# Sampled maxima of an attention kernel: two query blocks in one matmul, with the sampled keys in two corners of a tile

## The chip, the cores and the metric

The kernel runs on one core of a Trainium2 chip. The metric is the device time of one execution in microseconds; lower is better. The core's engines run side by side, each through its own list of instructions: TensorE (PE in the profile, its weight loads PEld), VectorE (DVE), ScalarE (ACT), GpSimd (POOL), and SyncE (SP), which here only issues DMAs. They wait for one another by semaphores.

## What is computed

One transformer layer over x of 4 x 2048 tokens and 256 features, in float32. After a layer norm come an attention of 16 heads with 16 features each and a small mixture of experts; both are added to x. The part that matters, of the reference:

```python
q_hel = einsum('bshd,hed->bshe', qh, Whel) + bhel        # 64 features per head
qn = l2norm over pairs, then "scrambled"; kn likewise
helical = einsum('bhpsc,bhptc->bhst', qn, kn) / p
dot = einsum('bshd,bthd->bhst', qh, kh) / sqrt(hd)
attn = softmax(0.5 * dot + 0.5 * helical)
out = einsum('bhst,bthd->bshd', attn, vh)
```

## The kernel before

There are three stages: `tokens` (layer norm, projections, experts; about 640 us), `attention` (about 3150 us) and `project`. The change is in `attention`, which goes through 64 heads (4 batches x 16), two per turn of a loop (`pair`), with s = 0 or 1 as the buffer of the head at hand.

**Scores and exponentials.** A head has 16 tiles of 128 keys, in two groups g of eight. A tile has two halves of 1024 queries; in a group, k = 0 to 15 counts the halves. For each k TensorE does four float32r matmuls of 512 columns (`score`, L854): two over 128 rows of `rows_a`, two over 114 rows of `rows_b`, into one of three double banks of PSUM (`BUF[k]` = k mod 3). ScalarE takes the exponential of the 1024 columns (`exp`, L806) into `probs`. Score k may start when exponential k - 3 is done. Behind the 16 scores of a group TensorE weighs the values (`weigh`, L866: 64 matmuls for eight tiles).

**The shift.** A softmax subtracts something near the row's maximum. This kernel takes each query's maximum over 128 sampled keys, 8 out of each 128, by the plain dot product (`maxima`, L899), and puts minus that value in two extra rows of the queries' tile, for the next head. The dot product runs over 48 rows: high part, low part, high part of the 16 features (so that products of split numbers come out in near float32 accuracy). Sixteen query blocks of 128 are the weights, one after the other, the sampled keys the moving operand: sixteen matmuls of 128 x 128, in two parts of eight. They stand in group 0 of head n, for head n + 1, between the scores and `weigh`. Their results go into the double banks 1 and 2 (`SPARE`), so part 0 waits for exponential 13 (the last of bank 1 in this group) and part 1 for exponential 14. VectorE reduces each part (`take_maxima`, L1018), takes `best` (L1023); at the end of group 1 TensorE turns it by a matmul with the identity (`turn_maxima`, L907) and VectorE splits it (L1030, L1032).

**The helical features.** `q_src` and `k_src` hold, for even and odd queries (the halves of a row, 1024 each), the same three copies of the 16 features, 48 rows for each parity, and two rows of ones for the bias: 98 rows. `helical` (L881) multiplies them with `hel_w`, eight times per head, 512 columns each. VectorE takes each result out of PSUM (L965) and normalises; ScalarE helps with a logarithm (L812) and an exponential (L817), called `prepare`, behind the sixteen exponentials of each group. SyncE places the features in `rows_a` and `rows_b` (L732).

**Loads.** At the start of head n SyncE loads the plain rows of head n + 1 into `rows_b` (L722), then the sources of head n + 2: the query source once the query helicals of head n + 1 are done, the key source once its key helicals are.

Of the kernel before, what the change touches and what calls it, by code (L numbers as in the profile page):

```python
# [7 lines left out]
F32 = mybir.dt.float32  # L8
# [22 lines left out]
GROWS = 6 * D + 2  # L31
# [589 lines left out]
def attention(nc, a, every_key):  # L621

    run = "again_" if every_key else ""
    with ExitStack() as ctx:
# [8 lines left out]
        src = [sb(f"{w}_src", [GROWS, HALF], F32R) for w in "qk"]  # L633
# [26 lines left out]
        const_ready, hel_w_in = sem("att_const_ready"), sem("hel_w_in")  # L660
        src_in, rows_in = [sem("q_src_in"), sem("k_src_in")], [sem("rows_in0"), sem("rows_in1")]
# [29 lines left out]
        O_STEPS = 4  # L691

        with nc.Block() as block:

            @block.sync
            def _(sp):
                def load_src(n, w):

                    rows = (a["QS"], a["KS"])[w][bass.ds(n, 1)]
                    for parity in range(2):  # L700
                        r, at = 3 * D * parity, parity * HALF
                        sp.dma_start(src[w][r:r + 2 * D, :].bitcast(F32),
                                     rows.rearrange("o a d t -> (o a d) t")[:, at:at + HALF]).then_inc(src_in[w], 16)
                        sp.dma_start(src[w][r + 2 * D:r + 3 * D, :].bitcast(F32),
                                     rows[:, 0].rearrange("o d t -> (o d) t")[:, at:at + HALF]).then_inc(src_in[w], 16)
# [42 lines left out]
                load_src(0, Q)  # L748
                load_src(0, K)
# [4 lines left out]
                load_src(1, Q)  # L754
                load_src(1, K)
# [5 lines left out]
                def pair(i, first, last):  # L761
                    for s in range(2):
# [5 lines left out]
                        if not last:  # L768
                            sp.wait_ge(hel_ready, (n + 1) * NHEL + NHEL // 2)
                            load_src(n + 2, Q)  # L770
                        if not last:
                            sp.wait_ge(v_ones_ready, n + 1)
                            load_v(n + 2, s)
                            sp.wait_ge(hel_ready, (n + 2) * NHEL)
                            load_src(n + 2, K)
                            load_hel_w(n + 2)
# [15 lines left out]
            @block.gpsimd  # L792
            def _(pool):
                pool.memset(size[:, :], 0.0)
                pool.memset(ones_col[:, :], 1.0)
                pool.memset(log_shift[:, :], LOG_SHIFT).then_inc(const_ready, 1)

            @block.scalar
            def _(act):
# [22 lines left out]

                prepare(0, Q)
# [21 lines left out]
            def _(pe):  # L845
# [24 lines left out]
                def helical(h, e):  # L870
                    w, chunk, mine = HELICAL[e]
                    if chunk == mine == 0:
                        pe.wait_ge(src_in[w], (h + 1) * SRC_IN)
                        if w == Q:
                            pe.wait_ge(hel_w_in, (h + 1) * 16)
                            if every_key:
                                wait(pe, max_taken, h * MAX_PARTS)
                        else:
                            wait(pe, shift_done, h)
                    wait(pe, hel_out, h * NHEL + e)  # L880
                    pe.matmul(ps_h, hel_w[:, mine, :], src[w][:, chunk * 512:(chunk + 1) * 512], start=True, stop=True).then_inc(hel_ready, 1)  # L881

                def maxima(h, s, uses, part):

                    if part == 0:
                        pe.wait_ge(rows_in[s], uses * ROWS_IN)
                        if every_key:
                            pe.wait_ge(hel_out, (h + 1) * NHEL)
                    q, k = rows_b[Q][s][HX:HX + 3 * D, :], rows_b[K][s][HX:HX + 3 * D, :]
                    if every_key:  # L890
                        blk, grp = part // KEY_GROUPS, part % KEY_GROUPS
# [17 lines left out]
                for e in range(NHEL):  # L909
                    helical(0, e)  # L910
# [4 lines left out]
                for e in range(NHEL // 2):  # L915
                    helical(1, e)
                pe.wait_ge(max_taken, MAX_PARTS)

                def pair(i, first, last):
                    for s in range(2):  # L920
                        n = i * 2 + s
                        more = not (last and s == 1)
                        for g in range(NG):
# [3 lines left out]
                            for k in range(HALVES):  # L927
# [3 lines left out]
                                if more and g == 0 and k % 2 and k < NHEL:  # L931
                                    helical(n + 1, NHEL // 2 + k // 2)
                                if not last and g == 1 and k % 2 and k < NHEL:
                                    helical(n + 2, k // 2)
# [17 lines left out]
            def _(dve):  # L952
                for w in BOTH:
                    dve.memset(src[w][6 * D:GROWS, :].bitcast(F32), 1.0)
# [54 lines left out]
                def take_maxima(h, part):  # L1009
# [5 lines left out]
                    else:  # L1015
                        half = TB // 2
                        dve.wait_ge(max_ready, h * MAX_PARTS + part + 1)
                        dve.tensor_reduce(row_max[:, 0, part * half:(part + 1) * half],  # L1018
                                          ps_s[:, SPARE[part], :].rearrange("p (r t) -> p r t", r=half), AX.X, ALU.max).then_inc(max_taken, 1)
# [270 lines left out]
```

## Time and profile before

| | |
|---|---|
| median of 3 timed runs | 3914.12 us (3910.41 to 3915.77) |
| the profiled execution | 3905.92 us, its span 3904.1 us |
| granted TensorE clock, mean | 0.986 |
| TensorE busy | 3759.5 us, 96% of the span |
| weight loads | 2699.3 us, 69% |
| VectorE | 2823.8 us, 72% |
| ScalarE | 2575.6 us, 66% |
| DMA | 465.28 MB, mean 119 GB/s |

Times without a unit are microseconds. A span goes from the first to the last instruction. Weight loads run beside matmuls, so PE and PEld are not to be added. Matmuls overlap in the engine: one of 512 columns is shown as 0.40 us long while the next starts 0.23 us after it. To see what a matmul costs in a row of its kind, take the distance of starts.

### The profile page before, as it was taken

What the parts mean: (1) busy time and instruction counts of PE and PEld (TensorE: products, weight loads), DVE (VectorE), ACT (ScalarE), POOL (GpSimd) and SP (SyncE); (2) the same over time, 40 slices, a digit from 0 to 9 for tenths busy, and PEclk for the clock granted to TensorE, in tenths of its full rate; (3) what the DMA queues carried; (4) which work ended last, traced back from release to release, by engine and by line L of the source; (5) the groups of instructions that cost most, each with busy time, mean ns of one, the idle gap of its engine ahead of it and who ended that gap; (6) DMA issues with size and microseconds to landing.
All of it is one profiled execution on the core that took longest, in us unless ns stands there. A gap on an engine that the chain in (4) does not pass through costs nothing. (4 is left out here: it accounts for less than half of the span.)

```text
span 3904.1 us, 62883 instructions
## 1 busy us (share of the span) xinstructions
PE 3759.5 (96%) x21986; PEld 2699.3 (69%) x21986; DVE 2823.8 (72%) x3688; ACT 2575.6 (66%) x2790; POOL 110.2 (3%) x61
## 2 busy tenths in 40 slices
PE   7999996799999999999999999999999999999986
PEld 6888885566666666666666666666666666666655
DVE  7776765777777777777777777777777777777732
ACT  4454442577777777777777777777777777777750
POOL 1211110000000000000000000000000000000000
PEclk9999997899999999999999999999999999999998
DMA  6645443545444544445555555454454555555418
GB/s 213 197 144 162 145 152 89 119 108 107 107 107 107 107 107 107 107 108 109 110 110 110 110 109 108 107 107 107 107 107 107 110 110 110 109 108 109 106 42 261
DMA packets 289742, 465.28 MB, mean 119 GB/s; under 512 B 66516, under 2 KB 155378, under 8 KB 279290
## 3 DMA queue, kind: packets, MB, share of 16 engines
q1 hardware_dynamic: 281210, 455.79, 50.0%
q10 hardware_dynamic: 8448, 8.39, 0.6%
q8 instruction: 50, 0.82, 0.1%
q14 instruction: 34, 0.28, 0.0%
HBM read 179.49 MB, written 82.18 MB: 67 GB/s over the span
## 5 line engine op out<-in xcount | busy, mean ns | idle before, releaser
L806 ACT ACTIVATE sb_probs<-ps_attention 128x1024 f32<-128x1024 f32 x2048 | 1970.6, 1028 | 800.4 <-PE ps_attention L854 730.6
L854 PE MATMUL ps_attention<-sb_qa,sb_ka 128*128 128x512 f32 x4096 | 1302.7, 399 | 5.9 <-DMA sb_qb<-sb_shift_lo 5.9
L854 PE MATMUL ps_attention<-sb_qb,sb_kb 114*128 114x512 f32 x4096 | 1289.4, 396 | 0.0
L854 PEld LDWEIGHTS ps_attention<-sb_qa,sb_ka 128*128 128x128 f32 x4096 | 767.0, 190 | 281.9 <-issue 112.8
L866 PE MATMUL ps_attention<-sb_probs,sb_v_ones 128*32 128x512 f32 x8192 | 916.2, 593 | 0.0
L854 PEld LDWEIGHTS ps_attention<-sb_qb,sb_kb 114*128 114x128 f32 x4096 | 776.2, 189 | 180.9
L866 PEld LDWEIGHTS ps_attention<-sb_probs,sb_v_ones 128*32 128x32 f32 x8192 | 355.0, 110 | 450.6 <-issue 271.8
L965 DVE COPY sb_q_own<-ps_attention 128x512 f32<-128x512 f32 x128 | 88.0, 688 | 249.7 <-PE ps_attention L881 249.7
L1071 DVE RECIPROCAL sb_o_sum<-sb_o_sum 128x512 f32<-128x512 f32 x64 | 214.6, 3353 | 2.2
L284 ACT ACTIVATE sb_hid<-ps_tokens,sb_b_sb 128x512 f32<-128x512 f32 x144 | 99.3, 690 | 112.5 <-PE ps_tokens L348 109.8
L348 PE MATMUL ps_tokens<-sb_xt_hi,sb_w_hi 128*128 128x512 f32 x416 | 166.7, 401 | 5.5 <-DVE sb_xt_lo L463 2.4
L1018 DVE TENSOR_REDUCE sb_row_max<-ps_attention 128x8 f32<-128x1024 f32 x128 | 150.8, 1220 | 22.3 <-PE ps_attention L899 22.3
L348 PE MATMUL ps_tokens<-sb_xt_lo,sb_w_hi 128*128 128x512 f32 x416 | 164.9, 396 | 0.0
L348 PE MATMUL ps_tokens<-sb_xt_hi,sb_w_lo 128*128 128x512 f32 x416 | 164.8, 396 | 0.0
L373 PE MATMUL ps_tokens<-sb_w_hi,sb_hid_hi 128*128 128x256 f32 x576 | 163.6, 284 | 0.0
L377 PE MATMUL ps_tokens<-sb_w_hi,sb_hid_lo 128*128 128x256 f32 x576 | 162.8, 283 | 0.8 <-DVE sb_hid_lo L501 0.8
L374 PE MATMUL ps_tokens<-sb_w_lo,sb_hid_hi 128*128 128x256 f32 x576 | 162.5, 282 | 0.0
L1030 DVE TENSOR_SCALAR sb_shift_hi<-ps_attention 16x128 fp32r<-16x128 f32 x64 | 17.8, 279 | 185.1 <-PE ps_attention L907 185.1
L965 DVE COPY sb_q_mate<-ps_attention 128x512 f32<-128x512 f32 x128 | 88.5, 692 | 85.7 <-PE ps_attention L881 85.7
L1058 DVE COPY sb_o_sb<-ps_attention 128x512 f32<-128x512 f32 x64 | 44.3, 692 | 141.4 <-PE ps_attention L866 141.4
L881 PE MATMUL ps_attention<-sb_q_src,sb_hel_w 98*128 98x512 f32 x256 | 104.6, 408 | 40.9 <-DMA sb_q_src<-QS 15.9
L899 PEld LDWEIGHTS ps_attention<-sb_kb,sb_qb 48*128 48x128 f32 x1024 | 120.5, 190 | 23.5 <-issue 23.5
(132 smaller groups left out, 4288.5 us busy)
## 6 DMA issues: line engine op xcount, KB each, us to landing
sb_ka<-sb_k_high SPq DMA_DIRECT2D x256, 256.0 KB, 4.3
sb_gate_b<-GS SPq DMA_DIRECT2D x32, 1024.0 KB, 6.3
sb_qa<-sb_q_high SPq DMA_DIRECT2D x128, 256.0 KB, 3.6
sb_qa<-sb_q_low SPq DMA_DIRECT2D x128, 256.0 KB, 4.7
sb_qb<-sb_q_high SPq DMA_DIRECT2D x128, 256.0 KB, 5.3
sb_kb<-sb_k_low SPq DMA_DIRECT2D x128, 256.0 KB, 5.3
sb_q_src<-QS SPq DMA_DIRECT2D x128, 128.0 KB, 5.5
sb_k_src<-KS SPq DMA_DIRECT2D x128, 128.0 KB, 2.5
```

Source lines behind the costliest of these rows:

```text
L348: mm = pe.matmul(out, lhs[l](c), rhs[r](c), start=(k == 0), stop=(k == len(terms) - 1))
L373: pe.matmul(out, hid_hi[:, e, s * P:(s + 1) * P], w2_hi[:, e, :], start=False, stop=False)
L374: pe.matmul(out, hid_hi[:, e, s * P:(s + 1) * P], w2_lo[:, e, :], start=False, stop=False)
L377: mm = pe.matmul(out, hid_lo[:, e, s * P:(s + 1) * P], w2_hi[:, e, :], start=False, stop=(e == NX - 1))
L806: act.activation(probs[:, tb % GROUP, half * HALF:(half + 1) * HALF], ps_s[:, BUF[k], :], ACT.Exp, scale=0.125).then_inc(exp_done, 1)
L854: mm = pe.matmul(ps_s[:, BUF[k], c * 512:(c + 1) * 512], rows[K][s][0:depth, tb * P:(tb + 1) * P], rows[Q][s][0:depth, at:at + 512], start ...
L866: mm = pe.matmul(ps_o[32 * c:32 * c + 32, :], v_ones[:, s, V_SLOT[tb], :], probs[:, tb % GROUP, c * 512:(c + 1) * 512], start=(tb == 0), s ...
L881: pe.matmul(ps_h, hel_w[:, mine, :], src[w][:, chunk * 512:(chunk + 1) * 512], start=True, stop=True).then_inc(hel_ready, 1)
L899: mm = pe.matmul(ps_s[:, SPARE[part], r * P:(r + 1) * P], q[:, blk * P:(blk + 1) * P], sample, start=True, stop=True)
L965: dve.tensor_copy(dst[:, :].rearrange("p (q i) -> p q i", q=2)[:, :, chunk * 256:(chunk + 1) * 256], ps_h.rearrange("p (i q) -> p q i", q= ...
L1018: dve.tensor_reduce(row_max[:, 0, part * half:(part + 1) * half], ps_s[:, SPARE[part], :].rearrange("p (r t) -> p r t", r=half), AX.X, ALU ...
L1071: dve.reciprocal(o_sum[:, :], o_sum[:, :]).then_inc(o_step, 1)
```

## The change

Query columns of `q_src` already hold even queries in rows 0 to 47 and odd queries in other rows. The second set now begins at row 64 (`PAR_ROW`), the ones fill rows 48 to 63, and the tile has 112 rows. `q_src` now has two buffers, since the maxima read it later than the helicals did. A new tile `k_sample` (112 x 256) holds the 128 sampled keys twice: rows 0 to 47 with columns 0 to 127, and rows 64 to 111 with columns 128 to 255; all else is zero. A matmul of a 128-column block of `q_src` with all of `k_sample` gives in its left half the products of 128 even queries, in its right half those of 128 odd ones. Eight matmuls of 256 columns stand where sixteen of 128 stood, over 112 rows instead of 48. ScalarE fills the two corners by two copies (`sample`), after exponential 9 of group 0 (`SAMPLE_AT`), and before that waits for the rows of the next head. TensorE waits for `sample_ready` instead of `rows_in`.

```diff
-GROWS = 6 * D + 2
+PAR_ROW = 4 * D
+GROWS = PAR_ROW + 3 * D
...
-        src = [sb(f"{w}_src", [GROWS, HALF], F32R) for w in "qk"]
+        q_src = [sb(f"q_src{s}", [GROWS, HALF], F32R) for s in range(2)]
+        k_src = sb("k_src", [GROWS, HALF], F32R)
+        k_sample = None if every_key else sb("k_sample", [GROWS, 2 * P], F32R)
...
+        SAMPLE_AT = 9
...
-                            sp.wait_ge(hel_ready, (n + 1) * NHEL + NHEL // 2)
-                            load_src(n + 2, Q)
+                            sp.wait_ge(max_ready, (n + 1) * MAX_PARTS)
+                            load_src(n + 2, Q, s)
...
+                def sample(h, s, uses):
+                    act.wait_ge(rows_in[s], uses * ROWS_IN)
+                    wait(act, max_ready, h * MAX_PARTS)
+                    keys = rows_b[K][s][HX:HX + 3 * D, :].rearrange("r (b t) -> r b t", b=TB)[:, :, 0:P // TB]
+                    for parity in range(2):
+                        r = PAR_ROW * parity
+                        last = act.activation(k_sample[r:r + 3 * D, parity * P:(parity + 1) * P].rearrange("r (b t) -> r b t", b=TB),
+                                              keys.bitcast(F32), ACT.Copy)
+                    last.then_inc(sample_ready, 1)
...
                                 exp(n, g, k)
+                                if g == 0 and k == SAMPLE_AT and not every_key and not (last and s == 1):
+                                    sample(n + 1, 1 - s, i + 1 + s)
...
-                        sample = k.rearrange("r (b t) -> r b t", b=TB)[:, :, 0:P // TB]
-                        for r in range(TB // 2):
-                            blk = part * (TB // 2) + r
-                            mm = pe.matmul(ps_s[:, SPARE[part], r * P:(r + 1) * P], q[:, blk * P:(blk + 1) * P], sample,
-                                           start=True, stop=True)
+                        for r in range(TB // 4):
+                            blk = part * (TB // 4) + r
+                            mm = pe.matmul(ps_s[:, SPARE[part], r * 2 * P:(r + 1) * 2 * P], q_src[s][:, blk * P:(blk + 1) * P],
+                                           k_sample[:, :], start=True, stop=True)
...
-                for w in BOTH:
-                    dve.memset(src[w][6 * D:GROWS, :].bitcast(F32), 1.0)
+                for src in (*q_src, k_src):
+                    dve.memset(src[2 * D:PAR_ROW, :].bitcast(F32), 1.0)
...
-                          ps_s[:, SPARE[part], :].rearrange("p (r t) -> p r t", r=half), AX.X, ALU.max).then_inc(max_taken, 1)
+                          ps_s[:, SPARE[part], :].rearrange("p (r q t) -> p r q t", q=2, t=P), AX.X, ALU.max).then_inc(max_taken, 1)
```

TensorE's list in the loop, at the end of group 0 of a head: the last score, the maxima of the next head, the start of weighing. Before:

```order
3061 L854 MATMUL ps_attention<-sb_qa,sb_ka 128x512 [waits exp_done]
3062 L854 MATMUL ps_attention<-sb_qa,sb_ka 128x512
3063 L854 MATMUL ps_attention<-sb_qb,sb_kb 128x512 x2
3064 L938 REGISTER_ALU
3065 L886 REGISTER_ALU [waits exp_done]
3066 L899 MATMUL ps_attention<-sb_kb,sb_qb 128x128 [waits rows_in1]
3067 L899 MATMUL ps_attention<-sb_kb,sb_qb 128x128 x7
3068 L938 REGISTER_ALU
3069 L899 MATMUL ps_attention<-sb_kb,sb_qb 128x128 [waits exp_done]
3070 L899 MATMUL ps_attention<-sb_kb,sb_qb 128x128 x7
3071 L46 ISA [waits v_ones_ready]
3072 L866 MATMUL ps_attention<-sb_probs,sb_v_ones 32x512 [waits exp_done,o_step]
```

And of the change, at the same place:

```order
3061 L876 MATMUL ps_attention<-sb_qa,sb_ka 128x512 [waits exp_done]
3062 L876 MATMUL ps_attention<-sb_qa,sb_ka 128x512
3063 L876 MATMUL ps_attention<-sb_qb,sb_kb 128x512 x2
3064 L963 REGISTER_ALU
3065 L924 MATMUL ps_attention<-sb_k_sample,sb_q_src 128x256 [waits sample_ready,exp_done]
3066 L924 MATMUL ps_attention<-sb_k_sample,sb_q_src 128x256 x3
3067 L963 REGISTER_ALU
3068 L924 MATMUL ps_attention<-sb_k_sample,sb_q_src 128x256 [waits exp_done]
3069 L924 MATMUL ps_attention<-sb_k_sample,sb_q_src 128x256 x3
3070 L47 ISA [waits v_ones_ready]
3071 L888 MATMUL ps_attention<-sb_probs,sb_v_ones 32x512 [waits exp_done,o_step]
```

Each part has four matmuls of 256 columns where it had eight of 128; both waits for exponentials stay, the second one now four matmuls behind the first.

ScalarE's list in the first heads, around the sixteen exponentials of group 0. Before:

```order
414 L828 ACT_TABLE_LOAD
415 L806 ACTIVATE sb_probs<-ps_attention 128x1024 [waits scores_ready] x16
416 L812 ACTIVATE sb_k_rough<-sb_k_mate 128x1024 [waits inv_ready,norm_ready]
417 L817 ACTIVATE sb_k_rough<-sb_k_rough,sb_log_shift 128x1024 [waits log_n_ready]
418 L806 ACTIVATE sb_probs<-ps_attention 128x1024 [waits scores_ready] x16
```

And of the change:

```order
416 L848 ACT_TABLE_LOAD
417 L814 ACTIVATE sb_probs<-ps_attention 128x1024 [waits scores_ready] x10
418 L837 ACTIVATE sb_k_sample<-sb_kb 48x128 [waits max_ready,rows_in1]
419 L837 ACTIVATE sb_k_sample<-sb_kb 48x128
420 L814 ACTIVATE sb_probs<-ps_attention 128x1024 [waits scores_ready] x6
421 L820 ACTIVATE sb_k_rough<-sb_k_mate 128x1024 [waits inv_ready,norm_ready]
422 L825 ACTIVATE sb_k_rough<-sb_k_rough,sb_log_shift 128x1024 [waits log_n_ready]
423 L814 ACTIVATE sb_probs<-ps_attention 128x1024 [waits scores_ready] x16
```

Two copies stand between the tenth and the eleventh exponential; no table load comes with them, and group 1 is as it was.

## Rows read from the trace of the kernel before

**Rows 1.** Busy time by stretches: stretch, length, each engine's busy us (instructions), clock, DMA.
```profile
0.00:600.00 600.00, 559.42 (x3456) 499.32 (x3457) 415.92 (x993) 282.95 (x434) 108.00 (x58) 0.99 0.54 167
1000.00:2000.00 1000.00, 1000.00 (x5832) 685.35 (x5831) 765.99 (x852) 738.86 (x757) 0.00 (x0) 1.00 0.51 108
```

**Rows 2.** The same view (PE, PEld, DVE, ACT, POOL) for one head.
```profile
2012.76:2060.90 48.14, 48.14 (x283) 33.03 (x282) 36.89 (x41) 36.27 (x37) 0.00 (x0) 1.00 0.50 109
```

**Rows 3.** Timeline around the maxima: start, duration, engine, line, operation, count.
```profile
2027.99 1.96 ACT L806 ACTIVATE sb_probs<-ps_attention 128x1024 f32<-128x1024 f32 x2
2028.26 0.63 PE L854 MATMUL ps_attention<-sb_qb,sb_kb 114*128 114x512 f32 x2
2028.82 2.00 PE L899 MATMUL ps_attention<-sb_kb,sb_qb 48*128 48x128 f32 x16
...
2028.98 0.50 PE L899 MATMUL ps_attention<-sb_kb,sb_qb 48*128 48x128 f32 x3
...
2030.75 1.50 PE L866 MATMUL ps_attention<-sb_probs,sb_v_ones 128*32 128x512 f32 x12
```

**Rows 4.** Timeline of TensorE, last group of the last head, without maxima.
```profile
3785.65 0.63 PE L854 MATMUL ps_attention<-sb_qb,sb_kb 114*128 114x512 f32 x2
3786.21 0.64 PE L866 MATMUL ps_attention<-sb_probs,sb_v_ones 128*32 128x512 f32 x4
```

**Rows 5.** Groups of instructions: count, busy, mean ns, idle before.
```profile
L806 ACT ACTIVATE sb_probs<-ps_attention 128x1024 f32<-128x1024 f32 x2048 | 1970.6, 1028 | 800.4 <-PE ps_attention L854 730.6
L854 PEld LDWEIGHTS ps_attention<-sb_qa,sb_ka 128*128 128x128 f32 x4096 | 767.0, 190 | 281.9 <-issue 112.8
L1018 DVE TENSOR_REDUCE sb_row_max<-ps_attention 128x8 f32<-128x1024 f32 x128 | 150.8, 1220 | 22.3 <-PE ps_attention L899 22.3
L899 PEld LDWEIGHTS ps_attention<-sb_kb,sb_qb 48*128 48x128 f32 x1024 | 120.5, 190 | 23.5 <-issue 23.5
```

**Rows 6.** Timeline of ScalarE, end of group 1 of a head.
```profile
2001.01 5.69 ACT L806 ACTIVATE sb_probs<-ps_attention 128x1024 f32<-128x1024 f32 x6
...
2006.60 1.05 ACT L812 ACTIVATE sb_q_rough<-sb_q_mate 128x1024 f32<-128x1024 f32 x1
```

**Rows 7.** Timeline of TensorE in the experts' second product.
```profile
302.52 0.28 PE L373 MATMUL ps_tokens<-sb_w_hi,sb_hid_hi 128*128 128x256 f32 x1
302.64 0.28 PE L374 MATMUL ps_tokens<-sb_w_lo,sb_hid_hi 128*128 128x256 f32 x1
302.76 0.29 PE L377 MATMUL ps_tokens<-sb_w_hi,sb_hid_lo 128*128 128x256 f32 x1
```

**Rows 8.** Timeline at the start of the attention stage, idle time in brackets.
```profile
642.49 0.91 DVE L954 MEMSET sb_k_src<- 2x1024 f32 x1 [0.16 <-issue]
...
659.92 0.68 DVE L965 COPY sb_q_own<-ps_attention 128x512 f32<-128x512 f32 x1
660.66 0.79 PE L881 MATMUL ps_attention<-sb_q_src,sb_hel_w 98*128 98x512 f32 x1 [7.33 <-DVE sb_q_own L965]
...
679.35 2.35 DVE L1018 TENSOR_REDUCE sb_row_max<-ps_attention 128x8 f32<-128x1024 f32 x2
```

**Rows 9.** Timeline of ScalarE in the token stage: small operations.
```profile
200.33 0.62 ACT L291 ACTIVATE sb_hid_hi<-sb_hid 128x512 fp32r<-128x512 f32 x1
...
203.09 2.70 ACT L291 ACTIVATE sb_hid_hi<-sb_hid 128x512 fp32r<-128x512 f32 x5
...
212.74 0.23 ACT L303 ACTIVATE sb_logs<-sb_one_ex 128x32 f32<-128x32 f32 x1 [2.33 <-DVE sb_one_ex L560]
212.87 0.67 ACT L273 ACTIVATE sb_qk_hi<-ps_tokens,sb_bqk_sb 128x512 fp32r<-128x512 f32 x1
```

**Rows 10.** Timeline of VectorE, start of group 1.
```profile
2040.16 0.69 DVE L965 COPY sb_q_own<-ps_attention 128x512 f32<-128x512 f32 x1 [3.98 <-PE ps_attention L881]
```

**Rows 11.** Timeline of the DMA queue, last loads of the next head's rows.
```profile
2013.13 0.83 SPq L722 DMA_DIRECT2D sb_kb<-KS  x2
```

**Rows 12.** Landing of all transfers into the keys' tile.
```profile
DMA to landing us min/median/max: 4.7/5.3/7.9
```

More of the change, by code:

```diff
@@ L696, in _, with load_src @@
             def _(sp):
-                def load_src(n, w):
+                def load_src(n, w, s):
+                    src = q_src[s] if w == Q else k_src
+                    landed = q_src_in[s] if w == Q else k_src_in
                     rows = (a["QS"], a["KS"])[w][bass.ds(n, 1)]
                     for parity in range(2):
[L701 to L705, printed above, removed]
+                        r, at = PAR_ROW * parity, parity * HALF
+                        sp.dma_start(src[r:r + 2 * D, :].bitcast(F32),
+                                     rows.rearrange("o a d t -> (o a d) t")[:, at:at + HALF]).then_inc(landed, 16)
+                        sp.dma_start(src[r + 2 * D:r + 3 * D, :].bitcast(F32),
+                                     rows[:, 0].rearrange("o d t -> (o d) t")[:, at:at + HALF]).then_inc(landed, 16)
                 def load_hel_w(n):
@@ L753, in _ @@
                 load_hel_w(1)
-                load_src(1, Q)
-                load_src(1, K)
+                load_src(1, Q, 1)
+                load_src(1, K, 1)
                 load_v(1, 1)
@@ L795, in _ @@
                 pool.memset(ones_col[:, :], 1.0)
+                if not every_key:
+                    pool.memset(k_sample[:, :].bitcast(F32), 0.0)
                 pool.memset(log_shift[:, :], LOG_SHIFT).then_inc(const_ready, 1)
@@ L821, in prepare @@
                     power(h, w)
+                def sample(h, s, uses):
[7 more added lines that the diff above has]
+                    last.then_inc(sample_ready, 1)
+                if not every_key:
+                    sample(0, 0, 1)
                 prepare(0, Q)
@@ L868, in weigh, with helical @@
                     mm.then_inc(pv_done, 1)
-                def helical(h, e):
+                def helical(h, e, s, uses):
                     w, chunk, mine = HELICAL[e]
+                    src = q_src[s] if w == Q else k_src
                     if chunk == mine == 0:
-                        pe.wait_ge(src_in[w], (h + 1) * SRC_IN)
                         if w == Q:
+                            pe.wait_ge(q_src_in[s], uses * SRC_IN)
                             pe.wait_ge(hel_w_in, (h + 1) * 16)
@@ L878, in helical @@
                         else:
+                            pe.wait_ge(k_src_in, (h + 1) * SRC_IN)
                             wait(pe, shift_done, h)
                     wait(pe, hel_out, h * NHEL + e)
-                    pe.matmul(ps_h, hel_w[:, mine, :], src[w][:, chunk * 512:(chunk + 1) * 512], start=True, stop=True).then_inc(hel_ready, 1)
+                    pe.matmul(ps_h, hel_w[:, mine, :], src[:, chunk * 512:(chunk + 1) * 512], start=True, stop=True).then_inc(hel_ready, 1)
                 def maxima(h, s, uses, part):
                     if part == 0:
-                        pe.wait_ge(rows_in[s], uses * ROWS_IN)
                         if every_key:
+                            pe.wait_ge(rows_in[s], uses * ROWS_IN)
                             pe.wait_ge(hel_out, (h + 1) * NHEL)
-                    q, k = rows_b[Q][s][HX:HX + 3 * D, :], rows_b[K][s][HX:HX + 3 * D, :]
+                        else:
+                            pe.wait_ge(sample_ready, h + 1)
                     if every_key:
+                        q, k = rows_b[Q][s][HX:HX + 3 * D, :], rows_b[K][s][HX:HX + 3 * D, :]
                         blk, grp = part // KEY_GROUPS, part % KEY_GROUPS
@@ L909, in _ @@
                 for e in range(NHEL):
-                    helical(0, e)
+                    helical(0, e, 0, 1)
                 for part in range(MAX_PARTS):
@@ L915, in _ @@
                 for e in range(NHEL // 2):
-                    helical(1, e)
+                    helical(1, e, 1, 1)
                 pe.wait_ge(max_taken, MAX_PARTS)
```

24 lines of the change are left out of this document (12 added, 12 removed).

## The prediction

> **What bounds the kernel now.** I read the time by stretches first [rows 1]. In every stretch of the attention stage TensorE is busy for the whole of it (1000.00 of 1000.00 us) at a granted clock of 1.00, that is 2.4 GHz; ScalarE has 0.74 and VectorE 0.77 of it. One head, split at its own phases, shows the same [rows 2]: 48.14 us, all TensorE, while ScalarE has 36.27 and VectorE 36.89. So TensorE's stream is the length of a head, and what is taken out of it comes off the time, as long as nothing it waits for ends later.
>
> Next, what the sampled maxima take of that stream [rows 3]: the last score matmul starts at 2028.49 (the row of 2028.26, second of two), the first maxima matmul at 2028.82, the weighing of values at 2030.75. A change from scores straight to weighing, in the last head, takes 0.33 us from start to start (3785.88 to 3786.21) [rows 4]. So the block of sixteen costs 2030.75 - 2028.49 - 0.33 = 1.93 us per head. Inside it the second matmul starts at 2028.98, 0.16 after the first [rows 3], and the other fourteen follow to the last start (2.00 long, less the 0.27 of one matmul: 2030.55), so 0.112 us each; the way into weighing then costs 0.20 to 0.21.
>
> Then ScalarE's rhythm, because the change puts work into it. Scores of a 1024-wide half tile take 4 x 0.233 = 0.933 us of TensorE where no helical matmul lies between (two last 0.63, one 0.40 [rows 3]). Six exponentials take 5.69 us and each lasts 1.03, so they start every 0.932 us [rows 5, 6]. Is that TensorE's pace, or ScalarE's own? The logarithm L812 at 2006.60 answers: it needs nothing of TensorE, only VectorE's q_mate, its row has no wait in brackets, and it starts 0.93 us after the last exponential's start (2001.01 + 5 x 0.932 = 2005.67) [rows 6]. ScalarE's own pace for 1024 columns is thus 0.93: in the second half of a group it has **no spare time** against TensorE's 0.933. What it loses there it does not win back before the group ends.
>
> **The change part by part.** *Sixteen matmuls of 128 columns become eight of 256.* The nearest row of that width is the expert network's: three kinds take turns with new weights each time, also fp32r, and start every 0.120 us (302.52, 302.64, 302.76) at a granted clock of 0.99 over that stage [rows 7, 1]. Contraction over 112 rows instead of 48 is no cost: loads last 190 ns at 48 and at 128 rows alike [rows 5]. The new block from the first maxima start: 0.16 + 6 x 0.120 to the last start, then 0.12 + 0.10 into weighing, 1.10 us; the old one was 1.93 (2028.82 to 2030.75). Full saving: **0.83 us per head**, if TensorE waits for nothing.
>
> *The wait inside the block.* Part 1 writes over the bank pair that exponential 14 reads, part 0 over that of exponential 13. Of the two exponentials of 2027.99 (1.96 us for both, so the second starts at 2028.92 [rows 3]) number 14 is the first and ends at 2029.02; number 13 ends 0.93 earlier, 2028.09. Today part 1 starts after eight matmuls, near 2029.76, long after. In the new order it would start after four: 2028.82 + 0.16 + 3 x 0.12 = 2029.34. An engine starts about 0.06 us after the other's end that it waited for (VectorE's copy ends 660.60, matmul starts 660.66) [rows 8]. So part 1 has only 2029.34 - 2029.08 = 0.26 us to spare, and ScalarE's new work is larger than that.
>
> *The two copies on ScalarE* (48 x 128 each, SBUF to SBUF, after the tenth exponential). No such row exists. Nearest: 32 columns take 230 ns, 512 columns from SBUF 621 ns [rows 9]; on that line 128 columns take 230 + 96 x 0.815 = 308 ns. Independent ones overlap: five of 512 take 2.70 us, so start every 0.52, 0.10 less than each lasts [rows 9]. Two copies therefore push the later exponentials back by D = 2 x 0.21 = **0.42 us**. Bounds: 0.26 (two at the 0.13 us between the starts of the 32-column row of 212.74 and its successor [rows 9]) and 0.62 (no overlap), and at the far end 1.04 (two at the 512-column pace). I take 0.42, since 128 columns lie between the two measured sizes and both copies are independent of each other and of the exponential before.
>
> For the same two copies the Trainium skill ("ScalarE: Activation LUTs", What ACT_TABLE_LOAD costs) gives an ACTIVATE with immediate operands as 186 ns + 0.833 ns per element with 93 ns of overlap between neighbours; by it a copy is 293 ns, D an estimated 0.40 and the time 1 us lower than mine. The pace that the same section gives for an exponential, 186 + 853 - 93 = 946 ns, would leave ScalarE a little behind TensorE, and the trace has 0.932.
>
> *What D does.* Scores: number k waits for exponential k-3. Exponential 12 ends at 2027.15 (2028.92 - 3 x 0.933 + 1.03), score 15 starts at 2027.79 (2028.49 - 3 x 0.233) [rows 3]: with 0.06 for the signal, 0.58 to spare, enough for 0.42. Part 0 has 2028.82 - 2028.15 = 0.67. Part 1: exponential 14 now ends 2029.44, the matmul starts at 2029.50 and not 2029.34, a wait of 0.16, plus 0.04 because the first of a row of matmuls takes 0.16 and not 0.12. Saving 0.83 - 0.20 = **0.63 us per head**. Behind that waiting matmul stand the 64 of weighing and the next scores; they come 0.63 earlier than now.
>
> *What else could be late next.* VectorE's two reductions wait 0.35 us for the first maxima now (22.3 us over 63 heads) [rows 5]; they may start 0.3 earlier, at the end of L982. The key logarithm starts D later, its power ends near 2032.5; VectorE wants it near 2032.1 and then stands idle 3.98 us before the next helical product [rows 10], so 0.4 us vanishes there. The shift rows and the placed keys, for which the next head waits, hang on the turn and the takes of the second group; their distance to the next head lies in a group that the change leaves alone. The query source's loads wait for other events, but both are over when the queue comes to them. The gate that matters is new: the copies wait for the next head's rows. The issue of the last two ends 2013.96 [rows 11], the tile's slowest landing is 7.9 us [rows 12], so 2021.9, and the copies start at 2028.92 - 6 x 0.933 + 0.93 = 2024.25: 2.3 us of cover. If it were gone, see the slow rival.
>
> *Small terms.* One more memset of 0.91 us ahead of the first load: +0.9 us [rows 8]. The first head's reductions start at 679.35 with no wait for the maxima before them [rows 8], so that block gains nothing; 63 heads count. The helical weights' 112 rows for 98 move by DMAs and by VectorE casts whose time goes by columns: nothing.
>
> **Sum.** 63 x 0.63 = 39.7, less 0.9, is 38.8 us. The profiled execution took 3905.9 us (span 3904.1), 8.2 below the median of the timed runs, 3914.1, which range over 5 us. 3905.9 - 38.8 = 3867.1 for one like it, and for the median 3914.1 - 38.8 = **3875.3**.
>
> **The rivals.**
> 1. *ScalarE's delay does not reach TensorE* (D at most 0.26, or won back): 63 x 0.83 - 0.9 = 51.4, time 3862.7. For it: 0.26 is the lower bound of D. Against: the 0.93 pace leaves no way to win anything back. Chance 0.2.
> 2. *The copies cost more* (0.62 to 1.04, say because the register arithmetic and two waits ahead of them break the overlap): the saving is 0.83 - (D - 0.26 + 0.04), so 0.43 per head at 0.62 (26.2 us, 3887.9) and 0.01 at 1.04 (nothing, 3914 to 3915). For it: no such copy is in the trace. Against: such register work already stands before every exponential. Chance 0.15, a fifth of it with no gain to be measured.
> 3. *The change doesn't shorten the block*: 256 columns cost twice the 0.112 of 128. Then the block stays at 1.9, part 1 starts late enough for any D, and the time is 3915. Against it stands the 0.120 of [rows 7], for the same width and weights. Chance 0.03.
> 4. *Slower: ScalarE stands at the copies for the next head's rows.* It executes in order, so exponentials 10 to 15 queue behind. It decides from D = 1.05, where 0.83 is used up: the rows would have to land after 2024.25 + 0.63 = 2024.88, 10.9 us after their issue. At 13 us D is 2.54, a loss of 1.49 per head, +94 and 0.9: 4009. Against: 7.9 us at most so far. Chance 0.04.
>
> The forecast has the rest, 0.58, its own range being D of 0.34 to 0.55 (0.71 to 0.50 per head), 3870 to 3884. The range 3861 to 3893 takes in rival 1 and most of rival 2 and leaves out under 2 in 10. A difference under 0.2% (8 us) can't be told from none here: faster 0.90, same 0.06, slower 0.04.
>
> **What the changed profile would show.** Eight maxima matmuls, starts 0.12 apart, with one gap near 0.2 to 0.3 between the fourth and fifth; two copies of about 0.3 us after the tenth exponential; exponential 14 ending 0.4 us later against the last score; weighing 1.3 us after the first maxima start, where 1.93 stood; a head of 47.6 us. Copies above 0.5 us, a wait of ScalarE for the rows, or eight matmuls 0.2 apart would prove it wrong; so would ScalarE making good its delay within five exponentials.

## The result: 0.5% faster, half of what was forecast

| | median | ratio to before, 95% interval |
|---|---|---|
| before | 3912.5 us | |
| the change | 3893.6 us (3891.4 to 3895.2, 5 runs) | 0.9952 (0.9941 to 0.9963) |

The median of before now rests on five runs; by the three known at the time of the prediction it was 3914.1. The change saves 18.8 us where 38.8 were forecast, and its time lies just above the range's upper end (3893). The profiled execution took 3893.9 us, its span is 3892.1.

TensorE no longer fills the stage. The same stretch as in [rows 1], and one head as in [rows 2] (stretch, length, then busy time of PE, PEld, DVE, ACT, POOL, clock, DMA):

```profile
1000.00:2000.00 1000.00, 997.09 (x5704) 670.61 (x5706) 771.53 (x858) 761.43 (x808) 0.00 (x0) 1.00 0.52 110
...
2005.04:2053.00 47.96, 47.84 (x276) 32.15 (x275) 36.98 (x41) 37.02 (x39) 0.00 (x0) 1.00 0.51 111
```

A head takes 47.94 us from first score to first score, 0.31 less than before (48.25, from 2012.76 to 2061.01 there). The groups that answer to [rows 5], with what their engine waited for:

```profile
L876 PEld LDWEIGHTS ps_attention<-sb_qa,sb_ka 128*128 128x128 f32 x4096 | 755.1, 190 | 311.6 <-issue 112.5 <-ACT sb_probs L814 35.9
L1043 DVE TENSOR_REDUCE sb_row_max<-ps_attention 128x8 f32<-128x1024 f32 x128 | 150.9, 1221 | 4.8 <-PE ps_attention L924 0.3
L924 PEld LDWEIGHTS ps_attention<-sb_k_sample,sb_q_src 112*128 112x128 f32 x512 | 72.7, 191 | 27.9 <-ACT sb_probs L814 20.5
L837 ACT ACTIVATE sb_k_sample<-sb_kb 48x128 fp32r<-48x128 f32 x128 | 39.4, 308 | 20.7 <-DMA sb_kb<-KS 18.3
```

The copies last 308 ns, to the nanosecond what the line through the two sizes gave. Never before the loop's copies does ScalarE wait for the next head's rows (its one DMA wait is at the start). What is new are two waits of TensorE for exponentials: one at the scores (35.9 us in all) and one at the maxima (20.5 us over 63 heads). The timeline of ScalarE around the copies in one head, then of TensorE with, last, its weight loads for the maxima (start, duration, engine, line; a bracket has the idle time before and what ended it):

```profile
2006.27 10.37 ACT L814 ACTIVATE sb_probs<-ps_attention 128x1024 f32<-128x1024 f32 x10 [5.16 <-PE ps_attention L876]
2016.66 0.63 ACT L837 ACTIVATE sb_k_sample<-sb_kb 48x128 fp32r<-48x128 f32 x2
2017.31 5.61 ACT L814 ACTIVATE sb_probs<-ps_attention 128x1024 f32<-128x1024 f32 x6
```

```profile
2017.74 0.63 PE L876 MATMUL ps_attention<-sb_qb,sb_kb 114*128 114x512 f32 x2
2018.39 0.74 PE L876 MATMUL ps_attention<-sb_qa,sb_ka 128*128 128x512 f32 x2
2018.97 0.63 PE L876 MATMUL ps_attention<-sb_qb,sb_kb 114*128 114x512 f32 x2
...
2021.31 1.49 PE L924 MATMUL ps_attention<-sb_k_sample,sb_q_src 112*128 112x256 f32 x8
2022.73 0.64 PE L888 MATMUL ps_attention<-sb_probs,sb_v_ones 128*32 128x512 f32 x4
...
2021.14 0.60 PEld L924 LDWEIGHTS ps_attention<-sb_k_sample,sb_q_src 112*128 112x128 f32 x4
2022.06 0.53 PEld L924 LDWEIGHTS ps_attention<-sb_k_sample,sb_q_src 112*128 112x128 f32 x4 [0.32 <-ACT sb_probs L814]
```

Exponential 9 starts at 2006.27 + 10.37 - 1.03 = 2015.61. The first copy starts 1.05 later, not 0.93; the second about 0.32 after it; exponential 10 at 2017.31. Without copies it would have started at 2016.54: **D = 0.77 us**, not 0.42. No boundary overlaps. Score 13 waits for exponential 10, which ends at 2018.34; it starts at 2018.39 where the run of matmuls would have had it at 2018.21, and its first two matmuls take 0.58 instead of 0.47: 0.18 + 0.11 = **0.29 us**. Between the fourth and the fifth maxima matmul lies the second wait, for exponential 14 (the bracket at 2022.06). Then the whole block: from the last score's last start (2021.08) to weighing (2022.73) 1.65 us, where before had 2028.49 to 2030.75, 2.26. That is 0.61 less, and 0.61 - 0.29 = 0.32 per head. 63 x 0.32 - 0.9 = 19.3 us, against 18.8 measured.

### The profile page after: what moved, and what is told of

The parts are those of the page before. It is cut to its first block and busy times, and to the rows that moved or that the text cites. A ratio compares the mean times of both kernels' runs of the same rounds, so it can differ in the third digit from the quotient of the medians.

```text
span 3892.1 us, 62112 instructions
## 1 busy us (share of the span) xinstructions
PE 3728.3 (96%) x21474; PEld 2639.0 (68%) x21474; DVE 2830.4 (73%) x3689; ACT 2622.5 (67%) x2918; POOL 110.4 (3%) x62
## 5 line engine op out<-in xcount | busy, mean ns | idle before, releaser
L876 PEld LDWEIGHTS ps_attention<-sb_qa,sb_ka 128*128 128x128 f32 x4096 | 755.1, 190 | 311.6 <-issue 112.5
L905 PE MATMUL ps_attention<-sb_q_src,sb_hel_w 112*128 112x512 f32 x256 | 104.6, 408 | 42.2 <-DMA sb_q_src<-QS 17.5
L502 DVE TENSOR_TENSOR sb_hid_lo<-sb_hid,sb_hid_hi 128x512 fp32r<-128x512 f32 x144 | 96.4, 688 | 35.1 <-ACT sb_hid_hi L292 30.9
```

The costliest lines, as they stand in the source:

```text
L876: mm = pe.matmul(ps_s[:, BUF[k], c * 512:(c + 1) * 512], rows[K][s][0:depth, tb * P:(tb + 1) * P], rows[Q][s][0:depth, at:at + 512], start ...
L905: pe.matmul(ps_h, hel_w[:, mine, :], src[:, chunk * 512:(chunk + 1) * 512], start=True, stop=True).then_inc(hel_ready, 1)
```

## The experiments

The theory: **ScalarE's copies overlap nothing and push the exponentials back 0.77 us, and TensorE pays for what exceeds its slack, at score 13 and at part 1.** Rival: the wide, deep matmuls or the second query buffer cost more than thought. Times below are medians; the medians of before beside them lay between 3910.7 and 3912.5. Code cuts are marked by dots.

| kernel | median | ratio, 95% interval |
|---|---|---|
| copies on VectorE | 3851.8 | 0.9847 (0.9834 to 0.9860) |
| the same, with the wait for the rows | 3852.4 | 0.9849 (0.9835 to 0.9862) |
| copies after exponential 5 | 3859.3 | 0.9869 (0.9854 to 0.9884) |
| one copy on each engine | 3865.4 | 0.9883 (0.9868 to 0.9898) |
| copies after exponential 7 | 3875.9 | 0.9904 (0.9890 to 0.9918) |
| the change (after 9) | 3893.6 | 0.9952 (0.9941 to 0.9963) |
| the same, keys read in one run | 3894.7 | 0.9950 (0.9936 to 0.9964) |
| copies on VectorE, sixteen deep narrow matmuls | 3903.1 | 0.9978 (0.9968 to 0.9988) |
| before, with two copies over 128 partitions | 3912.3 | 1.0002 (0.9993 to 1.0011) |
| before, with the two copies of the change | 3931.0 | 1.0044 (1.0031 to 1.0057) |

### Where the loss is

**No refill.**

```diff
-                                if g == 0 and k == SAMPLE_AT and not every_key and not (last and s == 1):
-                                    sample(n + 1, 1 - s, i + 1 + s)
...
-                            pe.wait_ge(sample_ready, h + 1)
+                            pe.wait_ge(sample_ready, 1)
```

> The changed kernel without the two copies inside the loop: the sampled keys of the first head stay in the tile, so the other heads' shifts come from wrong keys (left out: 63 refills). TensorE's matmuls are the same. Theory (ScalarE's copies cost the difference: they push the exponentials back by 0.77 us, of which 0.5 us per head reaches TensorE): the whole 0.83 us per head comes back, 51 us below before, about 3861. Rival (the eight wide matmuls, the second query buffer or the wider contraction cost more than thought): it stays near the changed kernel's 3894.

It took 13356 us: with shifts from the wrong keys the size measured at the end isn't below its bound, and the kernel goes through the whole attention again with every key. That time says nothing of the question, but the first pass in its trace does. TensorE's timeline there, at the end of group 0:

```profile
2002.86 0.63 PE L876 MATMUL ps_attention<-sb_qb,sb_kb 114*128 114x512 f32 x2
2003.33 1.12 PE L924 MATMUL ps_attention<-sb_k_sample,sb_q_src 112*128 112x256 f32 x8
2004.38 7.07 PE L888 MATMUL ps_attention<-sb_probs,sb_v_ones 128*32 128x512 f32 x64
```

From the last score's last start (2003.10) to weighing it takes 1.28 us, where the change takes 1.65, and a head of this pass takes 47.26 us (from 2034.62 to 2081.89), 0.99 less than before. So without the copies both waits are gone, with nothing moved to another engine. The next experiment has the right keys, and so a time.

**Copies on VectorE.** `sample` is moved from ScalarE's list to VectorE's, ahead of `norm(n + 1, K)`, with the same two waits.

```diff
...
+                        last = dve.tensor_copy(k_sample[r:r + 3 * D, parity * P:(parity + 1) * P].rearrange("r (b t) -> r b t", b=TB),
+                                               keys.bitcast(F32))
...
+                            if not every_key:
+                                sample(n + 1, 1 - s, i + 1 + s)
                             norm(n + 1, K)
```

> The changed kernel with the two copies on VectorE, ahead of the squares of the keys' features, and none on ScalarE. Theory: VectorE has the room (it stands idle 3 us before the next helical product), ScalarE's rhythm is that of before, no wait on TensorE: 51 us below before, about 3861. Rival (VectorE's later reductions or rough-root chain hold TensorE): between 3870 and 3894.

3851.8 us: 60.8 below before, more than the 51 that I had as the whole saving. TensorE is busy 1000.00 of 1000.00 us again, VectorE for 790.89. Its timeline at the maxima:

```profile
2004.94 0.63 PE L862 MATMUL ps_attention<-sb_qb,sb_kb 114*128 114x512 f32 x2
2005.18 1.14 PEld L910 LDWEIGHTS ps_attention<-sb_k_sample,sb_q_src 112*128 112x128 f32 x8
2005.41 1.12 PE L910 MATMUL ps_attention<-sb_k_sample,sb_q_src 112*128 112x256 f32 x8
2006.46 7.07 PE L874 MATMUL ps_attention<-sb_probs,sb_v_ones 128*32 128x512 f32 x64
```

From the last score's last start, 2005.18, to weighing 1.28 us: eight matmuls 0.12 apart ((1.12 - 0.28) / 7), and the first comes after 0.23, since its weights already load at 2005.18, during the last score. The wait for exponential 14 is gone. Against 2.26 that is **0.98 us per head**: 63 x 0.98 - 0.9 = 60.8. So both rivals fall, the one above (nothing in the wide matmuls costs more than thought, they cost less) and VectorE's lateness (it would have left 3870 or more). Of 0.98 the change loses 0.29 at score 13 and 1.65 - 1.28 = 0.37 at part 1.

**Before, with the copies.** Two copies as in the change, with only the wait for the rows ahead of them, into an unused tile, after exponential 9:

```diff
...
+                                if g == 0 and k == 9 and not every_key and not (last and s == 1):
+                                    dummy(1 - s, i + 1 + s)
```

> The kernel before, with the same two copies of 48 x 128 added after exponential 9, into a tile that nobody reads. Theory (the delay itself stops the scores): exponentials 0.77 us late, score 13 waits about 0.29 us, the sixteen narrow maxima matmuls hide the rest: 18 us slower than before, about 3931. Rival (ScalarE's delay only matters at part 1 of the maxima): no change, 3912.

3931.0 us, 18.5 slower, as expected to the microsecond; 63 x 0.29 = 18.3. So the rival falls (that the delay matters only at part 1). Its TensorE timeline has the same wait at score 13 and none at the sixteen maxima matmuls (PEld's bracket names what ended the idle time):

```profile
2035.73 0.63 PE L865 MATMUL ps_attention<-sb_qb,sb_kb 114*128 114x512 f32 x2
2036.37 0.30 PEld L865 LDWEIGHTS ps_attention<-sb_qa,sb_ka 128*128 128x128 f32 x2 [0.44 <-ACT sb_probs L807]
2036.37 0.73 PE L865 MATMUL ps_attention<-sb_qa,sb_ka 128*128 128x512 f32 x2
...
2039.38 2.00 PE L910 MATMUL ps_attention<-sb_kb,sb_qb 48*128 48x128 f32 x16
```

### How much of ScalarE's delay reaches TensorE

**After exponential 7, and after 5.**

```diff
-        SAMPLE_AT = 9
+        SAMPLE_AT = 7
```

> The changed kernel with the copies after exponential 7 instead of 9. Behind score 7 one more helical matmul of 0.23 us follows, in which ScalarE can catch up. Theory: of the delay of 0.77 some 0.45 is left at exponential 14, no score waits, part 1 waits about 0.2; saving 0.6 us per head, about 3876. Rival (the place of the copies doesn't matter, only that they are there): 3894. Second rival (the next head's rows haven't landed 2 us earlier in the head): ScalarE waits for them and the time is above 3894.

> The changed kernel with the copies after exponential 5. Two helical matmuls follow the scores 5 and 7, so ScalarE can win back 0.47 us and some 0.1 more; of 0.77 about 0.2 is left at exponential 14. Theory: hardly a wait on TensorE, 3852 to 3860, if the next head's rows have landed by then. Rival (they haven't: the copies come 7.5 us into the head, the rows are issued from 0.5 to 1.2 us before its start on and take up to 7.9): ScalarE stands waiting and the time is above that of the copies after exponential 7, 3876.

3875.9 and 3859.3 us, both where the theory had them. The copies are the same 0.63 us. TensorE's waits for exponentials fall, since each helical matmul behind an odd score gives ScalarE 0.23 us: at the maxima they are 18.4 us (copies after 7) and 0.6 (after 5), where the change has 20.5; at the scores 21.9 and none, where it has 35.9. So after 7 a score does still wait, against what I had expected. No copy of the loop waited for the rows at 7; at 5 the waits for that DMA add up to 18.7 us over two events, the longest of 18.6 at the start. So the next head's rows land in time even there.

**One copy on each engine.**

```diff
-                    for parity in range(2):
+                    for parity in range(1):
...
-                            pe.wait_ge(sample_ready, h + 1)
+                            pe.wait_ge(sample_ready, 2 * (h + 1))
```

and VectorE makes the other as above.

> The changed kernel with one of the two copies on VectorE and the other left on ScalarE after exponential 9. Both copies on ScalarE gave 3894, none 3852. ScalarE's delay is then 0.12 + 0.33 = 0.45 us. Theory (TensorE pays what exceeds its slack): no score waits, part 1 of the maxima does for about 0.25 and starts 0.1 slower; 0.6 of the 0.98 us per head is left, about 3875. Rival (any work of ScalarE at this place costs the same, or the loss is proportional): 3873 to 3894, if proportional 3873, if the same 3894.

3865.4 us, 10 below what I had expected, and both rivals fall: the loss against 3851.8 is 14, a third of the 42 that two copies cost. Most of the 10 us come from the delay:

```profile
1996.97 10.37 ACT L814 ACTIVATE sb_probs<-ps_attention 128x1024 f32<-128x1024 f32 x10 [5.16 <-PE ps_attention L876]
2007.36 0.31 ACT L837 ACTIVATE sb_k_sample<-sb_kb 48x128 fp32r<-48x128 f32 x1
2007.58 5.55 ACT L814 ACTIVATE sb_probs<-ps_attention 128x1024 f32<-128x1024 f32 x6
```

The exponential starts 0.22 after this copy and not 0.33: here they do overlap. Exponential 9 starts at 1996.97 + 10.37 - 1.03 = 2006.31, so D is 2007.58 - 2006.31 - 0.93 = 0.34 instead of 0.45, worth 63 x 0.11 = 7 us. A loss proportional to D would be 0.34 / 0.77 of 42, that is 18.5 us, not far from 14. That waits set in only above a slack is shown better by this kernel's scores, which no longer wait at all, and by two pairs in the kernel before: D of 0.38 costs nothing there (full copies, below), D of 0.77 costs 18.5 us (above).

### What kept the copies from overlapping

**Probes in idle time.** The kernel before, with copies behind ScalarE's `prepare`:

```diff
...
+                        for c in range(3):
+                            act.activation(probe_out[low:high, form * 3 + c, :].rearrange("r (b t) -> r b t", b=TB), source, ACT.Copy)
```

> The kernel before, with copies added on ScalarE in its idle time behind each logarithm and power: behind the keys' ones three of 48 x 128 read in runs of 8 from 32, then three of 48 x 128 read in one run; behind the queries' ones the same six with 128 partitions. The time should not move (they lie in 5 us of idle time). What keeps two copies from overlapping? Theory (runs of 8): pitch 0.32 us for the runs at 48 and 128 partitions, 0.21 for the flat ones. Rival (fewer partitions): 0.32 at 48, 0.21 at 128 partitions. Third (neither: a copy this short never overlaps a neighbour): 0.32 everywhere.

3912.8 us, one run. All three ideas fall: six copies take 1.29 us in both places, so they start 0.20 apart, in runs or flat, on 48 partitions or 128:

```profile
2012.46 1.29 ACT L835 ACTIVATE sb_probe_out<-sb_probe_in 128x128 fp32r<-128x128 f32 x6
...
2035.69 1.29 ACT L835 ACTIVATE sb_probe_out<-sb_probe_in 48x128 fp32r<-48x128 f32 x6
```

A detail points on: the 128-partition ones start 0.10 before their 128-partition predecessor ends (2011.41 + 1.15 = 2012.56), the 48-partition ones 0.02 after theirs (2034.52 + 1.15 = 2035.67).

**Flat keys**, in the change itself:

```diff
+                    keys = rows_b[K][s][HX:HX + 3 * D, 0:P].rearrange("r (b t) -> r b t", b=TB)
```

> The changed kernel, the copies read 128 keys in a row instead of 8 out of each 128 (left out: the spread of the sample). If reading in runs of 8 is what stops the overlap: the two copies cost 0.42 us and not 0.77, no score waits, 20 us lower than the changed kernel, 3874. If not: 3894.

3894.7 us: no difference.

**Mixed probes.** The same six, neighbours covering different partitions. In the first form only the rows written change in turn, in the second the rows read and written:

```diff
...
+                        if kind == 0:
+                            out_at, in_at, rows = (0, HX)[c % 2], HX, 3 * D
+                        else:
+                            out_at, in_at, rows = ((0, 0, P), (HX, HX, 3 * D))[c % 2]
```

> The kernel before, with six copies of 128 columns in ScalarE's idle time behind the logarithm and power. Behind the keys' ones all read rows 64 to 111 and write rows 0 to 47 and 64 to 111 in turn; behind the queries' ones they cover 128 partitions and rows 64 to 111 in turn. The time stays at 3912. Theory (different partitions, no overlap): starts 0.32 us apart in both. Rival (the shift between input and output alone): 0.32 in the first, 0.20 in the second. Third (neither matters): 0.20 in both, as it was with six alike.

3914.9 us, one run, and the first theory's numbers: six take 1.9 us, (1.90 - 0.31) / 5 = 0.32 apart, in both forms:

```profile
2011.20 1.89 ACT L835 ACTIVATE sb_probe_out<-sb_probe_in 128x128 fp32r<-128x128 f32 x6
...
2034.56 1.90 ACT L835 ACTIVATE sb_probe_out<-sb_probe_in 48x128 fp32r<-48x128 f32 x6
```

(The first row's form is that of its first instruction.) No wait stands between these copies, so it is not the waits that prevent the overlap.

**Full copies.** Before, with two copies of 128 x 128 after exponential 9:

```diff
...
+                    for c in range(2):
+                        act.activation(dummy_out[:, c, :].rearrange("r (b t) -> r b t", b=TB), source, ACT.Copy)
```

> The kernel before, with two extra copies on ScalarE after exponential 9, as in the earlier run, but over all 128 partitions and between tiles nobody else uses. The earlier pair of 48 partitions (from 64 to 0, and from 64 to 64) cost 0.77 us of ScalarE and 18 us of time. Theory (an operation does not overlap its predecessor when the two cover different partitions): here all have 128, each boundary overlaps, the delay is 0.4 us, no score waits, 3912. Rival (ScalarE with a backlog never overlaps a copy): 0.77 us again and 3931.

3912.3 us, no difference from before, where the 48-partition pair cost 18.5:

```profile
2014.00 10.37 ACT L810 ACTIVATE sb_probs<-ps_attention 128x1024 f32<-128x1024 f32 x10 [5.16 <-PE ps_attention L866]
2024.26 0.50 ACT L831 ACTIVATE sb_dummy_out<-sb_dummy_in 128x128 fp32r<-128x128 f32 x2
2024.65 5.58 ACT L810 ACTIVATE sb_probs<-ps_attention 128x1024 f32<-128x1024 f32 x6
```

Exponential 9 starts at 2023.34, so D = 2024.65 - 2023.34 - 0.93 = 0.38. The rival (a backlog prevents overlap) falls, and so does the wait for the rows as a cause, which stands ahead of this pair too. What is shown for the copies: neighbours of equal partitions overlap by about 0.1 us, and a change of partitions prevents it at every boundary but one. That one is the single copy above (from rows 64 to 111 into rows 0 to 47, then an exponential over all): it overlaps by 0.09.

Nor are equal partitions always enough. The logarithm behind a group's last exponential covers 128 partitions as that does. Before, then the change:

```profile
2013.99 15.96 ACT L806 ACTIVATE sb_probs<-ps_attention 128x1024 f32<-128x1024 f32 x16 [5.16 <-PE ps_attention L854]
2029.85 1.05 ACT L812 ACTIVATE sb_k_rough<-sb_k_mate 128x1024 f32<-128x1024 f32 x1
...
2017.31 5.61 ACT L814 ACTIVATE sb_probs<-ps_attention 128x1024 f32<-128x1024 f32 x6
2022.94 1.06 ACT L820 ACTIVATE sb_k_rough<-sb_k_mate 128x1024 f32<-128x1024 f32 x1
```

Before, it starts 0.10 ahead of the exponentials' end (2013.99 + 15.96 = 2029.95); in the change 0.02 behind it (2017.31 + 5.61 = 2022.92), on each of 63 heads, though six overlapping exponentials lie between it and the copies. Here it costs nothing, since idle time follows. With the full copies it overlaps (2024.65 + 5.58 = 2030.23, its start is 2030.07). So the copies over 48 partitions have an effect beyond their own boundaries; what it is, and which property of a pair decides, stays open.

### Where the 0.15 us more came from

**Sixteen deep narrow matmuls**, copies on VectorE:

```diff
...
-                            mm = pe.matmul(ps_s[:, SPARE[part], r * 2 * P:(r + 1) * 2 * P], q_src[s][:, blk * P:(blk + 1) * P],
-                                           k_sample[:, :], start=True, stop=True)
+                            for parity in range(2):
+                                at = (2 * r + parity) * P
+                                mm = pe.matmul(ps_s[:, SPARE[part], at:at + P], q_src[s][:, blk * P:(blk + 1) * P],
+                                               k_sample[:, parity * P:(parity + 1) * P], start=True, stop=True)
```

> The kernel with both copies on VectorE (3852), its eight matmuls of 256 columns split back into sixteen of 128 (one corner each), all over the 112 rows from partition 0. Compared with before it tells the width from the depth: same number and width as before, but whole-array matmuls where before's cover 48 rows from partition 64. In that kernel the first weights load during the last score, in the one before they don't (0.23 against 0.33 us to the first maxima matmul, 0.12 against 0.16 to the second). Theory (the change of the array's mode costs it): 0.15 us per head below before, 9 us: 3902. Rival (the separate wait for the rows costs it): no difference, 3911. In both the width alone is worth the rest, 50 us to 3852, 16 x 0.112 against 8 x 0.12.

3903.1 us, as the theory has it. The same sixteen matmuls of 128 columns as before, only over the whole array:

```profile
2026.80 0.63 PE L862 MATMUL ps_attention<-sb_qb,sb_kb 114*128 114x512 f32 x2
2027.27 1.90 PE L912 MATMUL ps_attention<-sb_k_sample,sb_q_src 112*128 112x128 f32 x16
...
2027.33 0.39 PE L912 MATMUL ps_attention<-sb_k_sample,sb_q_src 112*128 112x128 f32 x2
...
2029.10 7.07 PE L874 MATMUL ps_attention<-sb_probs,sb_v_ones 128*32 128x512 f32 x64
```

The first comes 0.23 after the last score's start (2027.04), weighing 2.06 after it where before had 2.26. The 0.2 lies in the way in: 0.33 against 0.23 us to the first matmul, and 0.16 against 0.06 to the second (2027.33). The way out is 0.20 to 0.21 in both. So the width is worth 2.06 - 1.28 = 0.78 us per head, and leaving the 48-row matmuls about 0.2: 63 x 0.2 - 0.9 = 11.7 us by the timeline, 8.8 by the medians, whose interval reaches from 5 to 13.

**The wait for the rows, put back.**

```diff
...
+                            pe.wait_ge(rows_in[s], uses * ROWS_IN)
                             pe.wait_ge(sample_ready, h + 1)
```

> The kernel with both copies on VectorE, and the wait for the next head's rows added back ahead of the maxima on TensorE, where the kernel before had it. It is always over by then. Theory (the mode costs the 0.15 us per head, not the wait): 3852 as without it. Rival (a further wait keeps the first weights from loading ahead): 9 us more, 3861.

3852.4 against 3851.8 us: the wait is free. So the late first weight load of before belongs to its matmuls themselves, and not to the wait. The weight loads of before, then of the sixteen deep ones:

```profile
2028.82 1.86 PEld L899 LDWEIGHTS ps_attention<-sb_kb,sb_qb 48*128 48x128 f32 x16 [0.37 <-issue]
...
2027.04 1.99 PEld L912 LDWEIGHTS ps_attention<-sb_k_sample,sb_q_src 112*128 112x128 f32 x16
```

In before the first load stands at 2028.82, with 0.37 us idle ahead of it; in the deep kernels it begins with the last score. Besides the number of rows, the two kernels differ in the first row (64 against 0) and in how the sampled keys are read (in runs of 8 against in one run); no run separates these. The Trainium skill ("TensorEngine Tiling (Array Packing)", Key Properties) says that changing the array's tiling mode drains TensorE. The 0.33 against 0.23 us would agree with that if the matmuls over 48 rows change the mode, which no run here shows.

## Why the prediction was wrong, point by point

- **TensorE bounds the kernel and each us taken from it counts**: right. With the copies elsewhere 0.98 us per head of it come off one for one (60.8 us).
- **The block, 1.10 instead of 1.93**: the width was right (0.120 apart), the sum of 0.83 too small. I gave the new block the old one's way in (0.33 to the first matmul, 0.16 to the second); they are 0.23 and 0.12: 0.15 us per head, 9 us where nothing waits.
- **A copy lasts 308 ns**: right for this pair; where neighbours overlap it lasts 0.29.
- **D = 0.42: the step that failed.** "Both copies are independent" was taken as reason enough for an overlap of 0.10 at each of three boundaries. All three were lost: D is 0.77, beyond even my "no overlap" of 0.62, because I had forgotten that the exponential before the copies also loses its overlap. Where all partitions are equal (the full copies) D is 0.38, so 0.42 was near for such copies, and wrong for these.
- **"Scores: 0.58 to spare, enough for 0.42"**: the slack was right, as 0.77 - 0.58 = 0.19 and the wait is 0.18. With the D of the runs it doesn't suffice, and the restart costs 0.11 more.
- **Part 1 waits, 0.20**: the place was right, the size 0.37. Beside the larger D, the slack of 0.26 was too large: with its faster way in the block reaches part 1 some 0.71 us after the last score's last start (0.23 + 4 x 0.12), not 0.85, so 0.12 is left. The gap between the fourth and fifth matmul, foretold at 0.2 to 0.3, is 0.39 (2021.31 + 3 x 0.12 to 2022.06).
- **No way to win D back before the group ends**: right in effect; lagging exponentials start every 0.916 us ((5.61 - 1.03) / 5), so only 0.017 per half tile come back. ScalarE's own pace was read as 0.93 from the logarithm's start and is 0.92.
- **What else could be late** (the reductions, the logarithm, the rows' landing): right; the root chain waits 42.9 us over 63 heads on VectorE, which costs nothing there.
- **Rival 2** ("the copies cost more") is what happened, for another reason than the register work that I named for it. Its own formula gives 0.83 - (0.77 - 0.26 + 0.04) = 0.28 per head, 16.7 us, near the 18.8 measured. That it comes so near is in part luck: the 0.15 that the block saves beyond the sum and the 0.14 that this takes from the slack cancel. The rival had a chance of 0.15; the range ended at a D of about 0.7.
- **Rivals 1, 3 and 4** did not happen. In rival 4 the sum is off: rows that land 13 us after 2013.96 make D 3.13 and not 2.54, a loss of 2.08 per head.

## What to carry to other kernels

A small operation slipped into a full engine's rhythm costs the distance of starts at each of its boundaries, and the overlap of neighbours is to be counted only where a row shows it for the same partitions on both sides, and the same operations. Work out the slack of each wait behind it, the nearest and the next: what exceeds it is paid once, with a restart of TensorE (0.11 us here) on top. Then ask which engine has room: here the same two copies on VectorE turned 0.5% into 1.5%, and so did, in part, a place from which the engine can catch up (after exponential 5, 1.3%).

## What the runs showed of the hardware that I had not expected

- On ScalarE two copies of 48 x 128 start 0.20 us apart when both cover the same partitions and 0.32 when they don't. The Trainium skill ("ScalarE: Activation LUTs", What ACT_TABLE_LOAD costs) states an overlap of about 93 ns between neighbours; the equal probes agree with it (0.09), the pairs over different partitions don't, and the measurement decides. Two neighbours over 128 partitions each, an exponential and a logarithm, don't overlap either once copies over 48 partitions came before (0.02 us apart, against 0.10 of overlap without them).
- Matmuls over 48 rows from partition 64 between matmuls over 114 and 128 rows cost about 0.2 us per block more than as many of the same width over 112 rows from partition 0, all of it in the way in (0.33 against 0.23 us to the first, 0.16 against 0.06 to the second).
- After a wait of 0.18 us TensorE's next two matmuls took 0.58 instead of 0.47 us, at a granted clock of 1.00.
